# Tile 0 by one-hot products and B by TensorE: a factorization tower on one core

## The chip, the cores and the metric

The kernel runs on one core of a Trainium2 chip. The metric is the time of one execution on the device in microseconds (us), the median of several runs. A difference under 0.3% can't be told from no change.

## The reference

For each of 1024 samples, 24 embedding rows of 16 floats are looked up (`e`, samples x 24 x 16). Three compressed interaction layers follow, then a small dense network:

```
e  = stack(tbl_f[ids[:, f]] for f in 0..23)
X1 = einsum('bfd,bhd,fho->bod', e, e,  W0)     # 24 x 24 pairs, 64 outputs
X2 = einsum('bfd,bhd,fho->bod', e, X1, W1)     # 24 x 64 pairs
X3 = einsum('bfd,bhd,fho->bod', e, X2, W2)     # 24 x 64 pairs
z  = concat(X1.sum(d), X2.sum(d), X3.sum(d))   # 192
h  = concat(z, dense_ctx)                      # 208
y  = relu(relu(h @ W_top1 + b1) @ W_top2 + b2) @ W_top3
```

Of the 24 tables nine have 1000 rows, seven 1250, three 12500 and five 125000.

## The kernel before

A tile is 128 samples (8 tiles), a unit is half a tile (`UNITS` = 16, 1024 columns of sample and dimension). For each unit the kernel forms products `Z` of 128 pairs at a time on VectorE (DVE), and TensorE (PE) contracts each with weights. The first layer has three such products (`cross1`, L327 and L378: `Z` from `A`, the fields spread over 128 partitions, and `C`, the other factor); the second has twelve (`cross2`, L339 and L401: `A` times `B`, a spread X1 that stands in PSUM as `ps_b`, with j = 0..3, three products for each). The third layer is made from sums over d (`turn_x2`, `turn_x0`, `sum_g`), four units at a time, and the dense network (`tower`) is worked on in the slots of the next four units.

GpSimd (POOL) gathers the embedding rows: one indirect DMA for each field of each tile (`gather`, L190), 24 a tile. Tile 0 is gathered without a pause; then POOL waits until the last part of tile 0 is stored (L198), and from tile 1 on every three gathers (`BURST`) have a memset of 768 columns and a wait for it ahead of them (L203 to L205), and a wait on DVE's progress (L207).

SyncE (SP) issues all other DMAs from one queue, in program order. The rows go to a scratch in DRAM (`store_rows`; tile 0 in three parts of 8 fields, L264 to L267, later tiles whole, `store_tile`), and from there come back spread: `load_a` three times a unit, `load_c` twice, 512 KB each. `A` has three buffers, `C` two. ScalarE (ACT) makes the third C from the two loaded ones (`copy_c`), reads out PSUM (`copy_x1` and others), and `copy_b` moves B into PSUM.

Of B, TensorE makes all four for unit 0 and j = 0 for every unit (`make_b`, L388: a product of X1 with a selecting matrix). For units 1 to 15, j = 1 to 3 come by DMA: `load_b` (L247) spreads X1 into `B_sb`, two DMAs for each of three k, and `copy_b` puts each into `ps_b`.

A slot (`slot(u)`) is the work of one unit. The first layer of unit u + 1 stands inside slot u: at n = 6 of its twelve products in slots 0 and 1, and ahead of the first in later slots (`x1_at`). SP's loop over u (L280) issues, in this order: the wait for the stored tile when u is even, C and A of unit u, B of unit u - 1, `store_tile((u + 1) // 2)` when u is odd, the quarters of u, and for u = 3 the weights of the tower. At the start DVE fills constants, waits for A and C of unit 0, and TensorE is kept busy with transposes (`keep_warm`).

Of the kernel before, what the change touches and what calls it, by code (L numbers as in the profile page):

```python
# [22 lines left out]
PAUSE = 768  # L23
# [41 lines left out]
def cin_tower(nc, dense_t, ids, tables, w0a, w0b, w1, w2, wt1, bt1, wt2, bt2, wt3, ident, mask, pick, out):  # L65
# [4 lines left out]
    with ctx:  # L70
# [58 lines left out]
        gathered_part = [sem(f"gathered_part{i}") for i in range(NI)]  # L129
# [57 lines left out]
        def _(pool):
# [8 lines left out]
            for f in range(F):  # L196
                gather(0, f, gathered_part[f // FR])
            pool.wait_ge(part_stored[NI - 1], 16)  # L198
            for t in range(1, TILES):
                if t >= 2:  # L200
                    wait_stored(pool, t - 2)
                for f in range(F):
                    if f % BURST == 0:  # L203
                        pool.memset(pause_sb[:, :], 0.0).then_inc(paused, 1)  # L204
                        pool.wait_ge(paused, (F * (t - 1) + f) // BURST + 1)  # L205

                    after(pool, z_ready, PER_SLOT * (2 * t - 5) + 2 * PER_SLOT * f // F)  # L207
                    gather(t, f, gathered[t % 2])

        @block.sync  # L210
        def _(sp):
# [8 lines left out]
            def store_rows(t, fs, stored):  # L220
                v = x0_dram[t:t + 1, fs, :].rearrange("t f (b d) -> (t b) f d", d=D)
                src = x0_rows[t % 2][:, D * fs.start:D * fs.stop].rearrange("p (f d) -> p f d", d=D)
                sp.dma_start(v, src).then_inc(stored, 16)
# [23 lines left out]
            def load_b(u, k):  # L247
# [4 lines left out]
                if u > 1:  # L252
                    sp.wait_ge(b_copied, (NJ - 1) * (u - 2) + k + 1)
# [119 lines left out]
        def _(pe):  # L373
            def keep_warm(n):
                for _ in range(n):
                    nc.tensor.transpose(ps_tower[:, 0:128], id_sb[:, :], id_sb[:, :])  # L376

# [158 lines left out]
            def slot(u):  # L536
# [311 lines left out]
```

## Time and profile before

| | us |
|---|---|
| median of 3 runs | 413.24 (412.1 to 413.53) |
| the profiled execution | 415.36 |
| its span | 413.6 |
| PE busy | 341.9 (83%) |
| DVE busy | 288.5 (70%) |
| ACT busy | 190.8 (46%) |
| POOL busy | 239.1 (58%) |

The span is the stretch from the first to the last instruction in the profile. Busy time of PE is modelled, since matmuls are pipelined. Of the 40 slices of the span, DVE is busy 2, 0, 0, 1, 3, 9, 3, 1 tenths in slices 1 and on, and 8 or 9 in nearly all later ones; POOL works from the start to about 300 us.

### The profile page before, as it was taken

How to read it: one execution, taken by the hardware profiler on the slowest of the kernel's cores; microseconds unless marked ns; L12 is line 12 of the kernel's file. 1: busy time of each engine (PE TensorE's matmuls, PEld its weight loads, DVE VectorE, ACT ScalarE, POOL GpSimd, SP SyncE). 2: the span in 40 equal slices, each digit the busy share in tenths (PEclk: the TensorE clock that was granted, in tenths of full speed). 3: DMA queues.
4: the chain of work that ended last, by engine and by line, in shares of the span. 5: the costliest groups of instructions: out<-in, count | busy, mean ns of one | idle time of the engine just before them, and what ended most of it. 6: DMA issues, size and time to landing. Idle time of an engine off the chain costs nothing.

```text
span 413.6 us, 6106 instructions
## 1 busy us (share of the span) xinstructions
PE 341.9 (83%) x2296; PEld 149.8 (36%) x2296; DVE 288.5 (70%) x277; ACT 190.8 (46%) x346; POOL 239.1 (58%) x252
## 2 busy tenths in 40 slices
PE   0045899619396799969999999799989999999997
PEld 0044422202041244424443435244434354343465
DVE  2001399319393899888899897889789989898800
ACT  1000025323331674646574756465737565745374
POOL 5775887788878888787788888888820000000000
PEclk9998699958889699989999999899999999999999
DMA  3355956399889997999799989998999799940000
GB/s 103 70 106 115 224 109 156 48 236 238 192 187 233 260 262 142 231 250 250 155 225 239 241 160 226 242 233 155 237 263 266 159 249 252 240 131 32 2 2 2
DMA packets 59263, 73.63 MB, mean 178 GB/s; under 512 B 31489, under 2 KB 36609, under 8 KB 59234
## 3 DMA queue, kind: packets, MB, share of 16 engines
q1 hardware_dynamic: 53090, 71.66, 74.7%
q0 software_dynamic: 6144, 1.59, 3.5%
q8 instruction: 18, 0.29, 0.3%
q14 instruction: 11, 0.09, 0.1%
HBM read 48.05 MB, written 1.58 MB: 120 GB/s over the span
## 4 chain that ended last, share of the span: by engine, by line
PE 44%; DMA 21%; POOL 12%; DVE 12%; issue 6%; ACT 2%; SPq 2%; ACTq 0%; DVEq 0%; POOLq 0%
PE ps_x L370 28%; DMA B_sb<-x_sb 12%; POOL x_rows L191 11%; DVE Z L347 10%; PE ps_tower L370 7%; DMA A<-x_scratch 6%; PE ps_turn L370 4%; PE ps_b L370 3%; DMA x_scratch<-x_rows 2%; PE ps_turn L415 2%; DVE Z L337 2%; POOL pause_sb L204 1%; DMA x_rows<-tbl,ids_sb 1%; PE ps_turn L423 1%; DVE z_q L352 1%
## 5 line engine op out<-in xcount | busy, mean ns | idle before, releaser
L191 POOL DMA_INDIRECT x_rows<-tbl,ids_sb x192 | 196.7, 1025 | 59.2 <-issue 33.6
L347 DVE TENSOR_TENSOR Z<-A,ps_b 128x1024 f32<-128x1024 f32 x192 | 221.3, 1215 | 7.7 <-PE ps_x L370 6.7
L370 PE MATMUL ps_x<-Z,w_sb 128*64 128x512 f32 x768 | 186.2, 605 | 1.3 <-ACT x_sb L623 0.7
L337 DVE TENSOR_TENSOR Z<-A,C 128x1024 f32<-128x1024 f32 x48 | 58.4, 1224 | 89.3 <-DMA A<-x_scratch 38.9
L370 PE MATMUL ps_x<-Z,w0s_sb 128*64 128x512 f32 x192 | 53.5, 676 | 33.5 <-DVE Z L337 33.2
L370 PEld LDWEIGHTS ps_x<-Z,w_sb 128*64 128x64 f32 x768 | 50.0, 138 | 81.5 <-issue 54.9
L618 ACT COPY ps_b<-B_sb 128x1024 f32<-128x1024 f32 x45 | 45.9, 1020 | 32.8 <-DMA B_sb<-x_sb 30.0
L635 ACT ACTIVATE x_diag<-ps_turn,mask_sb 128x192 f32<-128x192 f32 x128 | 50.6, 605 | 10.8 <-PE ps_turn L423 9.1
L204 POOL MEMSET pause_sb<- 128x768 f32 x56 | 42.4, 757 | 3.7 <-DMA x_scratch<-x_rows 3.7
L599 ACT COPY x_sb<-ps_x 128x512 f32<-128x512 f32 x16 | 9.4, 588 | 70.2 <-PE ps_x L370 70.2
L370 PEld LDWEIGHTS ps_x<-Z,w0s_sb 128*64 128x64 f32 x192 | 13.3, 149 | 66.9 <-issue 37.4
L376 PE MATMUL ps_tower<-id_sb 128*128 128x128 f32 x76 | 13.4, 354 | 26.6 <-DMA x_scratch<-x_rows 26.6
L608 ACT COPY C<-C 64x1024 f32<-64x1024 f32 x15 | 15.7, 1044 | 35.5 <-DMA C<-x_scratch 31.6
L370 PEld LDWEIGHTS ps_turn<-x_diag,x_rows 128*64 128x64 f32 x496 | 25.4, 137 | 17.2 <-issue 17.2
L648 ACT COPY G<-ps_turn 128x416 f32<-128x416 f32 x31 | 15.7, 506 | 33.8 <-PE ps_turn L370 33.8
L370 PE MATMUL ps_turn<-x_diag,x_rows 128*64 128x104 f32 x496 | 27.4, 253 | 0.0
L376 PEld LDWEIGHTS ps_tower<-id_sb 128*128 128x128 f32 x76 | 12.3, 188 | 30.1 <-issue 30.1
L370 PE MATMUL ps_b<-x_sb,pick_sb 64*128 64x512 f32 x76 | 21.2, 638 | 0.2 <-ACT x_sb L599 0.2
L415 PE MATMUL ps_turn<-id_sb,x_sb 128*128 128x128 f32 x64 | 11.9, 314 | 7.5 <-ACT x_sb L623 7.5
L609 ACT COPY C<-C 64x1024 f32<-64x1024 f32 x15 | 15.7, 1044 | 0.4
L370 PE MATMUL ps_tower<-h,wt_sb 128*64 128x256 f32 (+1 forms) x112 | 15.5, 379 | 0.4 <-ACT h L718 0.4
L415 PEld LDWEIGHTS ps_turn<-id_sb,x_sb 128*128 128x128 f32 x64 | 7.6, 155 | 21.6 <-ACT x_sb L623 15.0
(48 smaller groups left out, 146.6 us busy)
## 6 DMA issues: line engine op xcount, KB each, us to landing
A<-x_scratch SPq DMA_DIRECT2D x48, 512.0 KB, 13.4
B_sb<-x_sb SPq DMA_DIRECT2D x90, 256.0 KB, 12.7
C<-x_scratch SPq DMA_DIRECT2D x32, 512.0 KB, 14.8
x_rows<-tbl,ids_sb POOLq DMA_INDIRECT x192, 2.8
x_quarters<-x_scratch SPq DMA_DIRECT2D x16, 96.0 KB
x_scratch<-x_rows SPq DMA_DIRECT2D x7, 192.0 KB, 8.8
w_sb<-w SPq DMA_DIRECT2D x2, 384.0 KB, 3.9
C<-x_scratch SPq DMA_DIRECT2D x2, 256.0 KB
```

Source lines behind the costliest of these rows:

```text
L191: pool.indirect_dma_start(out=x0_rows[t % 2][:, f * D:(f + 1) * D], out_offset=None, in_=tables[f], in_offset=bass.IndirectOffsetOnAxis(ap ...
L204: pool.memset(pause_sb[:, :], 0.0).then_inc(paused, 1)
L337: nc.vector.tensor_tensor(Z[s % ZR][:, :], A[u % AS][i][:, :], C[u % 2][i][:, :], ALU.mult).then_inc(z_ready, 1)
L347: nc.vector.tensor_tensor(Z[s % ZR][:, :], A[u % AS][i][:, :], ps_b[j % 2][:, :], ALU.mult)\
L370: return nc.tensor.matmul(out, lhsT, rhs, start=start, stop=stop)
L376: nc.tensor.transpose(ps_tower[:, 0:128], id_sb[:, :], id_sb[:, :])
L415: last = nc.tensor.transpose(ps_turn[:, 128 * k:128 * (k + 1)], x2_sb[:, 128 * k:128 * (k + 1)], id_sb[:, :])
L608: nc.scalar.copy(c[NI - 1][0:64, :], c[1][64:128, :]).then_inc(c_copied, 1)
L609: nc.scalar.copy(c[NI - 1][64:128, :], c[0][0:64, :]).then_inc(c_copied, 1)
L618: nc.scalar.copy(ps_b[(k + 1) % 2][:, :], B_sb[k][:, :]).then_inc(b_copied, 1)
L635: last = nc.scalar.activation(x0_diag[u % 2][:, :, 0:F, b].rearrange("p (h k) f -> p k h f", k=2), ps_turn[:, 0:256].rearrange("p (k f h) ...
L648: nc.scalar.copy(G[:, :, at:at + ROWS_Q].rearrange("p j (k b) -> p k j b", b=RB), bank[:, 0:KB * J3 * RB].rearrange("p (k j b) -> p k j b" ...
```

## The change

Of tile 0, POOL gathers only the fields of the eight large tables (three of 12500 rows, five of 125000). The order of the fields is changed on the host so that these are the first eight; weights and ids are permuted to match. The other 16 fields are two sets of eight small tables. For each set, chunks of 128 table rows (8 chunks for the first set, 10 for the second, `HOT` = 18 in all) are loaded into SBUF, and the ids of tile 0 are loaded spread over 128 partitions (512 KB a set). DVE turns the ids into floats and, for each chunk, compares 1024 ids (8 fields by 128 samples) with the row numbers on the partitions (`is_equal`), which gives ones and zeros in `Z`; TensorE multiplies each field's 128 table rows by them: 8 matmuls a chunk, 16 by 128 outputs, at four column positions of `ps_b`, accumulated over the chunks. ACT copies the result out in four copies a set, TensorE turns it (`turn_small`), ACT copies it into `x0_rows[0]` and stores the set with a DMA of its own queue. The first set is turned after the third chunk of the second.

POOL no longer waits for tile 0's store, gathers tile 1 with no pause, and from tile 2 on has a memset of 288 columns ahead of each gather. TensorE makes B for j = 0 to 3 in units 0 to 3 (`PB` = 4); `load_b` and `copy_b` begin with unit 4. `FIRST` = (6, 6) is the same placing of the first layer as before; `make_b(u + 1, 0)` stays at n = 7. TensorE's start no longer waits for a store. Declarations, the passing of arguments, the order of ScalarE's `slot` (the same with `copy_b` left out for units 1 to 3) and the reshaping on the host are left out here.

```diff
-PAUSE = 768
+PAUSE = 288
...
-BURST = 3
+SETS = 2
+
+FIRST = (6, 6)
+
+PB = 4
...
-    return j + 1 if u == 0 else NJ + u
+    return NJ * u + j + 1 if u < PB else NJ * PB + u - PB + 1
...
+    CR = small_tables.shape[0]
+    HOT = [(k, c) for k in range(SETS) for c in range(chunks[k])]
...
-            for f in range(F):
-                gather(0, f, gathered_part[f // FR])
-            pool.wait_ge(part_stored[NI - 1], 16)
+            for f in range(FR):
+                gather(0, f, first_gathered)
             for t in range(1, TILES):
                 if t >= 2:
                     wait_stored(pool, t - 2)
                 for f in range(F):
-                    if f % BURST == 0:
+                    if t >= 2:
                         pool.memset(pause_sb[:, :], 0.0).then_inc(paused, 1)
-                        pool.wait_ge(paused, (F * (t - 1) + f) // BURST + 1)
+                        pool.wait_ge(paused, F * (t - 2) + f + 1)
 
                     after(pool, z_ready, PER_SLOT * (2 * t - 5) + 2 * PER_SLOT * f // F)
                     gather(t, f, gathered[t % 2])
...
+            sp.dma_start(small_rows_sb[:, :], small_rows).then_inc(small_rows_in, 16)
+            sp.dma_start(mask_sb[:, :], mask).then_inc(mask_in, 16)
+            for k in range(SETS):
+                src = small_ids[k:k + 1, :].to_broadcast([CR, FR * TILE_ROWS])
+                sp.dma_start(small_ids_sb[k][:, :], src).then_inc(small_ids_in[k], 16)
+                at = slice(sum(chunks[:k]), sum(chunks[:k + 1]))
+                sp.dma_start(small_sb[:, at, :, :], small_tables[:, at, :, :]).then_inc(small_in[k], 16)
...
-                if u > 1:
-                    sp.wait_ge(b_copied, (NJ - 1) * (u - 2) + k + 1)
+                if u > PB:
+                    sp.wait_ge(b_copied, (NJ - 1) * (u - 1 - PB) + k + 1)
...
+            sp.wait_ge(first_gathered, 16 * FR)
+            store_rows(sp, 0, slice(0, FR), part_stored[0])
             for i in range(NI):
-                sp.wait_ge(gathered_part[i], 16 * FR)
-                store_rows(0, slice(FR * i, FR * (i + 1)), part_stored[i])
                 sp.wait_ge(part_stored[i], 16)
...
                 if u == 2:
-                    for k in range(NJ - 1):
-                        load_b(u - 1, k)
                     store_tile(1)
...
-                if u > 2:
+                if u > PB:
                     for k in range(NJ - 1):
                         load_b(u - 1, k)
...
+            for k in range(SETS):
+                nc.vector.memset(x0_small[k][:, :], 0.0).then_inc(small_ids_ready, 1)
+            dve.wait_ge(small_rows_in, 16)
+            for n, (k, c) in enumerate(HOT):
+                if c == 0:
+                    dve.wait_ge(small_ids_in[k], 16)
+                    nc.vector.tensor_copy(small_ids_f32[k][:, :], small_ids_sb[k][:, :]).then_inc(small_ids_ready, 1)
+                    dve.wait_ge(small_ids_ready, SETS + k + 1)
+                after(dve, hot_used, n - ZR + 1)
+                nc.vector.tensor_scalar(Z[n % ZR][0:CR, :], small_ids_f32[k][:, :], small_rows_sb[:, c:c + 1],
+                                        None, ALU.is_equal).then_inc(hot_ready, 1)
...
-                    if u == 0 or j == 0:
+                    if u < PB or j == 0:
                         dve.wait_ge(b_made, made_b(u, j))
                     else:
-                        dve.wait_ge(b_copied, (NJ - 1) * (u - 1) + j)
+                        dve.wait_ge(b_copied, (NJ - 1) * (u - PB) + j)
...
+            def turn_small(k):
+                pe.wait_ge(ident_in, 16)
+                pe.wait_ge(small_copied, 4 * (k + 1))
+                for half in range(2):
+                    last = nc.tensor.transpose((ps_turn, ps_x2)[k][:, TILE_ROWS * half:TILE_ROWS * (half + 1)],
+                                               x0_small[k][:, TILE_ROWS * half:TILE_ROWS * (half + 1)], id_sb[:, :])
+                last.then_inc(small_turned, 1)
...
+                    if n == 0 and 0 < u < PB:
+                        make_b(u, 1)
                     cross2(u, n)
                     if n == 0 and u == 1:
                         turn_x2(u - 1)
-                    if n in (2, 5) and u == 0:
+                    if n in (2, 5) and u < PB:
                         make_b(u, n // NI + 2)
                     if u > 0 and n in (2, 4):
                         sum_g(u - 1, n // 2 - 1)
                     if n == 7:
                         turn_x0(u)
-                        if u + 1 < UNITS:
-                            make_b(u + 1, 0)
+                    if n == max(x1_at(u) + 1, 7) and u + 1 < UNITS:
+                        make_b(u + 1, 0)
...
-            pe.wait_ge(ident_in, 16)
-            pe.wait_ge(part_stored[1], 16)
+            for n, (k, c) in enumerate(HOT):
+                if c == 0:
+                    pe.wait_ge(small_in[k], 16)
+                pe.wait_ge(hot_ready, n + 1)
+                for f in range(FR):
+                    g, half = f % 4, f // 4
+                    last = mm(ps_b[k][32 * g:32 * g + D, 512 * half:512 * half + TILE_ROWS], small_sb[:, n, f, :],
+                              Z[n % ZR][0:CR, TILE_ROWS * f:TILE_ROWS * (f + 1)], c == 0, c == chunks[k] - 1)
+                last.then_inc(hot_used, 1)
+                if c == 2 and k > 0:
+                    turn_small(0)
+            turn_small(SETS - 1)
             keep_warm(WARM[0])
...
+            act.wait_ge(small_ids_ready, SETS)
+            for k in range(SETS):
+                act.wait_ge(hot_used, sum(chunks[:k + 1]))
+                for g in range(4):
+                    nc.scalar.copy(x0_small[k][32 * g:32 * g + D, :].rearrange("p (h b) -> p h b", h=2),
+                                   ps_b[k][32 * g:32 * g + D, :].rearrange("p (h b) -> p h b", h=2)[:, :, 0:TILE_ROWS])\
+                        .then_inc(small_copied, 1)
+                act.wait_ge(small_turned, k + 1)
+                nc.scalar.copy(x0_rows[0][:, FR * D * (k + 1):FR * D * (k + 2)].rearrange("p (f d) -> p f d", d=D),
+                               (ps_turn, ps_x2)[k][:, 0:2 * TILE_ROWS].rearrange("p (f e) -> p f e", e=32)[:, :, 0:D])\
+                    .then_inc(small_ready, 1)
+                act.wait_ge(small_ready, k + 1)
+                store_rows(act, 0, slice(FR * (k + 1), FR * (k + 2)), part_stored[k + 1])
...
+    rows = [a[f"tbl_{f}"].shape[0] for f in range(F)]
+    by_size = sorted(range(F), key=lambda f: rows[f])
+    sets = [by_size[:FR], by_size[FR:SETS * FR]]
+    order = by_size[SETS * FR:] + sets[0] + sets[1]
+    cr = 128
+    chunks = [-(-max(rows[f] for f in fs) // cr) for fs in sets]
+    small_tables = np.zeros((FR, sum(chunks) * cr, D), np.float32)
+    for k, fs in enumerate(sets):
+        at = cr * sum(chunks[:k])
+        for n, f in enumerate(fs):
+            small_tables[n, at:at + rows[f]] = a[f"tbl_{f}"]
```

## Rows read from the trace of the kernel before

**Rows 1.** Windows: stretch, us, busy PE, PEld, DVE, ACT, POOL, granted clock, DMA share, GB/s.

```profile
80.00:150.00 70.00, 44.98 (x220) 14.41 (x222) 42.77 (x39) 24.90 (x40) 57.04 (x60) 0.80 0.95 222
213.25:334.59 121.34, 117.06 (x766) 49.05 (x765) 106.41 (x96) 69.42 (x123) 72.51 (x75) 0.99 0.99 220
```

**Rows 2.** Timeline, the start: start, duration, engine, line, operation [idle before it, releaser].

```profile
2.95 1.08 POOL L191 DMA_INDIRECT x_rows<-tbl,ids_sb  x1 [2.50 <-DMA ids_sb<-ids]
5.93 0.36 DVE L324 TENSOR_TENSOR w0s_sb<-w_sb,w0m_sb 128x192 f32<-128x192 f32 x1
31.85 1.37 POOL L191 DMA_INDIRECT x_rows<-tbl,ids_sb  x1 [0.30 <-issue]
34.69 0.37 SPq L223 DMA_DIRECT2D x_scratch<-x_rows  x1
36.85 0.51 SPq L239 DMA_DIRECT2D C<-x_scratch  x1
41.48 1.23 DVE L337 TENSOR_TENSOR Z<-A,C 128x1024 f32<-128x1024 f32 x1 [9.08 <-DMA C<-x_scratch]
51.64 6.88 DVE L347 TENSOR_TENSOR Z<-A,ps_b 128x1024 f32<-128x1024 f32 x6 [0.59 <-PE ps_b L370]
```

**Rows 3.** Timeline, from tile 1's last gathers to the first layer of unit 2.

```profile
73.28 0.95 POOL L191 DMA_INDIRECT x_rows<-tbl,ids_sb  x1 [0.31 <-issue]
89.82 1.23 DVE L337 TENSOR_TENSOR Z<-A,C 128x1024 f32<-128x1024 f32 x1 [13.73 <-DMA A<-x_scratch]
94.41 1.23 DVE L337 TENSOR_TENSOR Z<-A,C 128x1024 f32<-128x1024 f32 x1 [0.92 <-DMA A<-x_scratch]
```

**Rows 4.** Timeline, from tile 2's last gather to the first layer of unit 4.

```profile
111.69 0.94 POOL L191 DMA_INDIRECT x_rows<-tbl,ids_sb  x1 [0.30 <-issue]
114.03 0.36 SPq L223 DMA_DIRECT2D x_scratch<-x_rows  x1
138.49 1.23 DVE L337 TENSOR_TENSOR Z<-A,C 128x1024 f32<-128x1024 f32 x1 [0.96 <-DMA A<-x_scratch]
```

**Rows 5.** Timeline, last gathers of tiles 3, 4, 7; last first-layer products of units 6, 8, 14.

```profile
148.55 0.94 POOL L191 DMA_INDIRECT x_rows<-tbl,ids_sb  x1 [0.30 <-DVE Z L347]
176.88 1.23 DVE L337 TENSOR_TENSOR Z<-A,C 128x1024 f32<-128x1024 f32 x1 [1.06 <-DMA A<-x_scratch]
186.95 0.95 POOL L191 DMA_INDIRECT x_rows<-tbl,ids_sb  x1 [0.31 <-issue]
218.12 1.23 DVE L337 TENSOR_TENSOR Z<-A,C 128x1024 f32<-128x1024 f32 x1 [1.09 <-DMA A<-x_scratch]
300.28 1.98 POOL L191 DMA_INDIRECT x_rows<-tbl,ids_sb  x1 [0.31 <-issue]
340.35 1.23 DVE L337 TENSOR_TENSOR Z<-A,C 128x1024 f32<-128x1024 f32 x1 [0.76 <-DMA A<-x_scratch]
```

**Rows 6.** Timeline, POOL and DVE in slot 0, where the first layer of unit 1 stands.

```profile
58.43 3.49 DVE L337 TENSOR_TENSOR Z<-A,C 128x1024 f32<-128x1024 f32 x3
58.55 1.91 POOL L191 DMA_INDIRECT x_rows<-tbl,ids_sb  x1 [0.30 <-issue]
61.49 1.26 POOL L191 DMA_INDIRECT x_rows<-tbl,ids_sb  x1 [0.27 <-POOL pause_sb L204]
65.25 0.75 POOL L204 MEMSET pause_sb<- 128x768 f32 x1
```

**Rows 7.** Timeline, prices on TensorE and ScalarE.

```profile
34.72 1.97 PE L376 MATMUL ps_tower<-id_sb 128*128 128x128 f32 x16
44.67 3.68 PE L376 MATMUL ps_tower<-id_sb 128*128 128x128 f32 x16
56.19 1.13 PE L370 MATMUL ps_b<-x_sb,pick_sb 64*128 64x512 f32 x4
74.60 0.88 PE L370 MATMUL ps_turn<-x_diag,x_rows 128*64 128x104 f32 x16
176.56 0.54 ACT L667 COPY z<-ps_tower 64x128 f32<-64x128 f32 x2
```

More of the change, by code:

```diff
@@ L84, in cin_tower @@
         first_sb = sb("first_sb", [128, RB])
+        small_sb = sb("small_sb", [CR, len(HOT), FR, D])
+        small_rows_sb = sb("small_rows_sb", [CR, max(chunks)])
+        small_ids_sb = [sb(f"small_ids_sb{k}", [CR, FR * TILE_ROWS], mybir.dt.int32) for k in range(SETS)]
+        small_ids_f32 = [sb(f"small_ids_f32_{k}", [CR, FR * TILE_ROWS]) for k in range(SETS)]
+        x0_small = [sb(f"x0_small{k}", [128, 2 * TILE_ROWS]) for k in range(SETS)]
         pause_sb = sb("pause_sb", [128, PAUSE])
@@ L128, in cin_tower @@
         ids_in = sem("ids_in")
-        gathered_part = [sem(f"gathered_part{i}") for i in range(NI)]
+        first_gathered = sem("first_gathered")
+        small_rows_in = sem("small_rows_in")
+        small_in = [sem(f"small_in{k}") for k in range(SETS)]
+        small_ids_in = [sem(f"small_ids_in{k}") for k in range(SETS)]
         gathered = [sem(f"gathered{p}") for p in range(2)]
@@ L182, in wait_stored, with store_rows @@
                 engine.wait_ge(x0_stored[t % 2], 16 * ((t + 1) // 2))
+        def store_rows(queue, t, fs, stored):
+            v = x0_dram[t:t + 1, fs, :].rearrange("t f (b d) -> (t b) f d", d=D)
+            src = x0_rows[t % 2][:, D * fs.start:D * fs.stop].rearrange("p (f d) -> p f d", d=D)
+            queue.dma_start(v, src).then_inc(stored, 16)
         block = ctx.enter_context(nc.Block())
@@ L218, in _ @@
             sp.dma_start(w1_sb[:, :, :, :], w1).then_inc(w1_in, 16)
[L220 to L223, printed above, removed]
             def store_tile(t):
                 sp.wait_ge(gathered[t % 2], 16 * F * ((t + 1) // 2))
-                store_rows(t, slice(0, F), x0_stored[t % 2])
+                store_rows(sp, t, slice(0, F), x0_stored[t % 2])
             def rows_of(u, at, n):
@@ L731, in slot @@
                     copy_x2(u - 1)
-                if 2 <= u < UNITS - 1:
+                if x1_at(u) == 0 and u + 1 < UNITS:
                     copy_x1(u + 1)
@@ L744, in slot @@
                     copy_g(u - 1, 0)
-                    copy_b(u, 2)
+                    if u >= PB:
+                        copy_b(u, 2)
                     copy_g(u - 1, 1)
-                if u == 1:
-                    copy_c(2)
-                if u < 2:
+                if u > 0 and x1_at(u) > 0:
+                    copy_c(u + 1)
+                if 0 < x1_at(u) <= NP2 // 2:
                     copy_x1(u + 1)
-                elif u + 2 < UNITS:
+                if x1_at(u) == 0 and x1_at(u + 1) == 0 and u + 2 < UNITS:
                     copy_c(u + 2)
@@ L765, in slot @@
                     copy_y(g - 1)
-                if u + 1 < UNITS:
+                if x1_at(u) > NP2 // 2:
+                    copy_x1(u + 1)
+                if PB <= u + 1 < UNITS:
                     copy_b(u + 1, 0)
-                if u == 1:
-                    copy_c(3)
+                if x1_at(u) > 0 and x1_at(u + 1) == 0:
+                    copy_c(u + 2)
             act.wait_ge(mask_in, 16)
             nc.scalar.copy(first_sb[:, :], mask_sb[:, :])
+            act.wait_ge(small_ids_ready, SETS)
[11 more added lines that the diff above has]
+                store_rows(act, 0, slice(FR * (k + 1), FR * (k + 2)), part_stored[k + 1])
             copy_x1(0)
@@ L813 @@
                 w0b[g, :, i] = w0[(FR * i + g) % F, FR * i:FR * (i + 1)]
-    w1 = a["L0_rec_W1"].reshape(NI, FR, HR, NJ, H).transpose(2, 1, 0, 3, 4)
-    w2 = a["L0_rec_W2"].reshape(F // 2, 128, H).transpose(1, 0, 2)
+    w1 = a["L0_rec_W1"].reshape(F, H, H)[order].reshape(NI, FR, HR, NJ, H).transpose(2, 1, 0, 3, 4)
+    w2 = a["L0_rec_W2"].reshape(F, H, H)[order].reshape(F // 2, 128, H).transpose(1, 0, 2)
     wt1 = a["W_top1"]
@@ L842 @@
     out = nc.dram_tensor("y", (1, BATCH), F32, kind="ExternalOutput").ap()
-    cin_tower(nc, ap["dense_t"], ap["ids"], [ap[f"tbl_{f}"] for f in range(F)], ap["w0a"], ap["w0b"],
-              ap["w1"], ap["w2"], (ap["wt1_z1_dense"], ap["wt1_z2_z3"]), ap["bt1"], ap["wt2"], ap["bt2"],
+    cin_tower(nc, ap["dense_t"], ap["ids"], [ap[f"tbl_{f}"] for f in order], ap["small_ids"], ap["small_tables"],
+              ap["small_rows"], chunks, ap["w0a"], ap["w0b"], ap["w1"], ap["w2"], (ap["wt1_z1_dense"], ap["wt1_z2_z3"]), ap["bt1"], ap["wt2"], ap["bt2"],
               ap["wt3"], ap["ident"], ap["mask"], ap["pick"], out)
```

21 lines of the change are left out of this document (15 added, 6 removed).

## The prediction

> **What bounds the kernel now.** I read the windows by stretch first, since the shares of the whole span mix stages. Between 213.25 and 334.59 us, six slots, PE is busy 117.06 of 121.34 us and the DMA share is 0.99: a slot takes 20.2 us there, and PE and the DMA engines fill it. Between 80 and 150 us PE is busy only 44.98 of 70 us and DVE 42.77 [rows 1]. So the room is in the first 150 us, and the timeline says who takes it.
>
> At the start nothing is multiplied until 51.64 us, when the second layer of unit 0 begins [rows 2]. Tile 0's 24 gathers stand one behind another on POOL, 23 steps from 2.95 to 31.85, 1.257 us a step; the last part is stored from 34.69, and C is asked for at 36.85, so it landed 2.16 us after the issue [rows 2]. From there to 51.64 are 14.8 us of loads, three products, their read-out and the first B.
>
> Then tile 1. POOL waited for tile 0's store and pauses, and its 24th gather begins at 73.28. DVE stands idle 13.73 us for A of unit 2 and finishes that unit's first layer at 94.41 + 1.23 = 95.6, 21.4 us after POOL's last gather ended at 74.2 [rows 3]. Tile 2 is the same: the last gather ends at 112.6, the first layer of unit 4 at 139.7, 27.1 us later [rows 4]. That chain (gather, landing, store, and behind the store in SP's order the quarters and the tower's weights, then C and A) is what sets the early time. Tile 3: gather ends at 149.5, first layer of unit 6 at 178.1, 28.6 us later [rows 5]. Tile 4: 187.9 and 219.3, 31.4 us [rows 5]. From there on POOL gets ahead: its last gather of all begins at 300.28, while unit 14's first layer ends at 341.6 [rows 5], 39.3 us after the gather's end, so the late tiles wait less for POOL than for SP's order and full queues.
>
> **The change, part by part.** I put the end of the first layer of unit 4 (139.7 before) and of unit 6 (178.1 before) in the middle, since both ends of the change meet there, and work out each from two sides: from the gathers, and from the compute.
>
> Gathers. 32 gathers now run without a pause: 2.95 + 31 x 1.257 + 0.95 = 42.9 us. Added to this is what DVE takes from POOL. In slot 0, three DVE products of two SBUF operands take 3.49 us in one run, and the two gathers beside them take 1.91 and 1.26 us against 1.08 or 0.95 elsewhere [rows 2, 3, 6]: 0.96 + 0.31 = 1.27 us lost, 0.36 us for each us of such DVE work. The three products of unit 0 and three of unit 1 cost 1.3 us or a little more. The 18 comparisons and two conversions are operations that no row shows. Nearest is the product of 1024 columns, 1.23 us [rows 2]; it bounds them above (20 x 1.23 = 24.6 us); below it is the product of 192 columns, 0.36 us [rows 2], 7.2 us for 20. Whether they hold POOL up is open: nothing at the lower end, 24.6 x 0.36 = 8.9 us at the upper. I take 4 us, between them. Tile 1's last gather then ends at 42.9 + 1.3 + 4 = 48.2 instead of 74.2, with 44 and 53 as the ends.
>
> The Trainium skill (GPSIMD Engine Reference, Specifications) says that POOL's SBUF interfaces are shared with VectorE and contend with it in a two-port mode or with two SBUF inputs; the gathers beside the products show the second case, at 0.36 us lost per us. Its page VectorE: DVE Perf Modes (The perf-mode tier table) gives a single-source fp32 operation in SBUF such a mode, 1227 ns for 2048 columns. By the two together a comparison would be an estimated 0.69 us, and 20 of them would hold POOL up for 5 us, 1 us more than I take. It speaks against the change, but only by that much.
>
> From tile 2 on a gather has its own pause. A pause of 768 columns is 0.75 us [rows 6], and 0.27 us pass before the next gather (the idle in the row at 61.49). Scaled down, 288 columns are 0.28 us, with a fixed part 0.35 us; a step is 0.32 + 0.27 + 0.95 = 1.54 us, and 24 make 37.0, against 8 x (0.76 + 0.27 + 3 x 0.95 + 2 x 0.30) = 35.8 before. With the 2 us that DVE's products take from each tile (tile 2 took 112.6 - 74.2 = 38.4, tile 3 took 36.9) it is 39.0 a tile. So tile 2's last gather ends at 87.2, tile 3's at 126.2, tile 7's at 282.
>
> From gather to product. Tile 2's 27.1 us stay: the store, quarters and the tower's eight weight DMAs are in SP's queue as before. That gives 87.2 + 27 = 114.2 for unit 4. Tile 3's 28.6 us lose some of their crowding, since the six B DMAs of unit 3 are no longer behind it; I take 26, so 152 for unit 6.
>
> Compute. Where DVE isn't starved it needs 12 second-layer products at 1.147 us (6.88 / 6) [rows 2], three first-layer ones in 3.49 [rows 6], and 0.6 for the sum of X1: 17.9 us a unit; with one handover I take 18.5 in slots 1 to 3. From the first second-layer product (U0) to the end of unit 4's first layer are two slots and a bit: 17.6 + 17.9 + 18.5 + 3.5 = 57.5 us. So compute alone has unit 4 there at U0 + 57.5, and the gathers decide as long as U0 is under 114.2 - 57.5 = 56.7.
>
> The new start. The first id set is SP's fourth DMA, 2.1 us in; 512 KB of C landed 4.6 us after the issue (36.85 to 41.48) [rows 2], so DVE begins at about 7 and ends its 20 operations between 7 + 7.2 = 14 and 7 + 24.6 = 32 us. PE has 8 matmuls a chunk, 16 records. If they run beside one another as the pairs of the 104-column group do (16 records in 0.88 us [rows 7]), a chunk is 0.9 us, and under DVE's upper price; if four run at once, half of it, 18 x 0.44 = 8 us behind the first at 9, so not before 17. I take PE's 0.9: 9 + 16 = 25. Behind the last chunk come four copies on ACT (0.27 each, from two in 0.54), two transposes (0.25), one more copy (0.3) and the store (2.2): 3.9 us [rows 7, 2]. The second set is in DRAM between 21 and 36, at 29 by the value taken, against 36.85 before; the eight gathers and set one are earlier. U0 follows 14.8 us later: 36 to 51, and 44 as taken. The stall removed at the start is thus worth 0 to 15 us by itself, and nothing of it counts while the gathers decide: that is the cover of all the 18 comparisons and 144 matmuls, and it is gone above 56.7.
>
> B by TensorE. Nine more `make_b` at 1.13 us [rows 7] are 10.2 us of PE in slots 1 to 3. PE's share of such a slot: 15 contractions of about 0.86, 4 x 1.06 for B, and about 2.3 for the turns and sums, 19 us at most if nothing overlaps; it lies beside DVE's 17.9, in a stretch where PE was idle a third of the time [rows 1]. I count 0.6 us a slot, which is in the 18.5. What goes is 18 DMAs of 256 KB (some 20 us of DMA time at the 222 GB/s of rows 1), nine ACT copies, and ACT's wait for them that held back `copy_c` behind it in its queue. It costs SP nothing.
>
> Sum. Unit 4: 114.2 instead of 139.7, 25.5 us. Unit 6 from compute: 114.2 + 14.4 (rest of slot 3) + 19.4 (slot 4) + 3.5 = 151.5; from the gathers 152. Gain 26. From there on the pair of slots takes what it took, 40.9 us mean (163.5 / 4 for units 6 to 14) [rows 5], since PE and the DMA engines bind and B is loaded again; the gathers need 39.0 a tile and don't bind: tile 7 ends 282 + 27 = 309, unit 14 is due at 341.6 - 26 = 315.6. So 26 us stay to the end. 415.36 - 26 = 389.4 for an execution like the profiled one, and since that one lies 2.1 us over the median of the runs, 387 for the median.
>
> **The rivals.** One, the start decides after all (0.13). If the matmuls of a chunk don't overlap at all, each of its 16 records costs what a 128-column transpose does, 0.123 us (1.97 / 16) [rows 7]: 18 x 16 x 0.123 = 35.4 us, begun at 9, U0 = 9 + 35.4 + 3.9 + 14.8 = 63, unit 4 at 120.6, gain 19: 394. For it: no row shows four column positions. Against it: the pairs of the 104-column row. Two, the loop behind is freed too (0.17). If the pairs shrink from 40.9 to 39 because POOL, now 26 us ahead, no longer delays stores, it gives 4 x 1.9 = 7.6 more: 379. For it: DVE still waits for A in late rows (0.76 to 1.09) [rows 5]. Against it: DMA share 0.99 and PE at 96% [rows 1].
>
> Three, the other sign (0.05): the one-hot matmuls serial and at half the clock. At 44.67 sixteen transposes took 3.68 us, 0.23 each, and PE is idle before this work begins [rows 7]. 18 x 16 x 0.23 = 66 us; U0 = 9 + 66 + 18.7 = 94, unit 4 at 151.5, 12 us later than before: 425. It decides from U0 = 139.7 - 57.5 = 82, which is 3.0 us a chunk. Four, the change doesn't do what it says (0.03): POOL's progress wait, or its share of the ring, keeps tile 1 as late as before, and what is left is B by PE, worth nothing where tile 1 is awaited: 412. What it waits for (L207) is a negative count in tile 1, so I give it little.
>
> **How the numbers follow.** The forecast, 387, has 0.62; its own range is 382 to 392 from the ends of the lock (4 and 9 us against 4 taken is -4 to +5). The range 378 to 397 takes in rivals one and two for the most part and leaves out some 0.18. Faster by over 0.3% (what can be told from no change) 0.93, within 0.02, slower 0.05.
>
> **What would show it.** Right: tile 1's last gather ends at 44 to 53 and the store is issued within 4 us; the first second-layer product between 36 and 51; DVE's wait for A of unit 2 under 3 us, for unit 4 still there with 5 to 10 us; slots 1 to 3 at 18 to 19 us apart from it; pairs of slots at 40 to 42 us from unit 6 on. Wrong: a chunk over 1.3 us; gathers over 1.5 us in tile 0 and 1; PE behind DVE in slots 1 to 3; or pairs of slots under 40 us with POOL ahead.

## The result, and the profile after

| | us |
|---|---|
| before, median of 10 runs | 413.35 (411.45 to 415.04) |
| changed, median of 10 runs | 387.48 (385.14 to 390.05) |
| ratio, 95% interval | 0.9382 (0.935 to 0.9413) |
| changed, profiled execution and its span | 387.09 and 385.2 |

The medians include executions in a slower state of the chip where there were any, and the ratios leave them out.

The forecast was 387. The time is right; what holds the late slots at their length is not what the prediction said, and two terms were out by several us each in opposite directions. The table sets the milestones side by side ("first layer" is the end of the third `cross1` product of that unit, worked out from the start and length of its group on DVE).

| us | before | forecast | changed |
|---|---|---|---|
| last one-hot matmul ends | - | 25 | 21.6 |
| second layer of unit 0 begins | 51.6 | 44 | 44.2 |
| tile 1's gathers end | 74.2 | 48.2 | 45.5 |
| first layer of unit 2 | 95.6 | - | 76.1 |
| tile 2's gathers end | 112.6 | 87.2 | 85.4 |
| first layer of unit 4 | 139.7 | 114.2 | 112.4 |
| tile 3's gathers end | 149.5 | 126.2 | 125.8 |
| first layer of unit 6 | 178.1 | 152 | 150.1 |
| tile 7's gathers end | 302.3 | 282 | 288.2 |
| first layer of unit 14 | 341.6 | 315.6 | 313.4 |

Between the profiled executions 27.3 us of the 28.4 of span are there at unit 4's first layer; the ten slots up to unit 14's take 201.0 us against 201.9.

The first view is the timeline of the changed kernel's start, in the columns of [rows 2]. In L346 stand the comparisons, in L406 the one-hot matmuls, in L838 the copies of `ps_b`.

```profile
7.39 0.69 DVE L343 CAST small_ids_f<-small_ids_sb 128x1024 f32<-128x1024 int32 x1 [5.97 <-DMA small_ids_sb<-small_ids]
8.12 5.39 DVE L346 TENSOR_SCALAR Z<-small_ids_f,small_rows_sb 128x1024 f32<-128x1024 f32 x8
...
14.22 6.72 DVE L346 TENSOR_SCALAR Z<-small_ids_f,small_rows_sb 128x1024 f32<-128x1024 f32 x10
...
17.28 4.35 PE L406 MATMUL ps_b<-Z,small_sb 128*16 128x128 f32 x112
...
21.69 1.53 ACT L838 COPY x_small<-ps_b 16x256 f32<-16x256 f32 x4 [4.04 <-PE ps_b L406]
...
22.65 0.55 SPq L263 DMA_DIRECT2D C<-x_scratch  x1
23.24 0.60 SPq L258 DMA_DIRECT2D A<-x_scratch  x1
...
24.28 0.37 ACTq L206 DMA_DIRECT2D x_scratch<-x_rows  x1
...
30.11 0.51 SPq L263 DMA_DIRECT2D C<-x_scratch  x1
...
35.41 1.23 DVE L373 TENSOR_TENSOR Z<-A,C 128x1024 f32<-128x1024 f32 x1 [6.81 <-DMA C<-x_scratch]
```

A comparison takes 0.67 us (6.72 / 10), and TensorE keeps up: seven chunks, 112 records, in 4.35 us. The comparisons are over at 20.9 and the matmuls at 21.6. Then the store of the second set, issued at 24.28, is followed by the request for C only at 30.11: 5.8 us, where the small store of the kernel before landed in 2.2 [rows 2]. The windows of the two stretches (columns of [rows 1]), the changed kernel first:

```profile
24.30:30.10 5.80, 5.80 (x41) 5.46 (x41) 1.23 (x1) 0.00 (x0) 4.32 (x5) 0.78 0.87 189
```

```profile
34.69:36.85 2.16, 1.99 (x18) 1.73 (x16) 0.00 (x0) 0.00 (x0) 0.00 (x0) 1.00 0.29 30
```

The DMA share is 0.87 against 0.29: C and A of the first set, requested at 22.65 and 23.24, are still on their way.

The next is the timeline of the changed kernel around units 2 and 4, DVE's rows and SP's, that answer to [rows 3, 4].

```profile
51.75 0.37 SPq L206 DMA_DIRECT2D x_scratch<-x_rows  x1
55.75 1.21 SPq L263 DMA_DIRECT2D C<-x_scratch  x2
...
74.85 1.23 DVE L373 TENSOR_TENSOR Z<-A,C 128x1024 f32<-128x1024 f32 x1 [3.72 <-ACT C L665]
...
86.80 0.36 SPq L206 DMA_DIRECT2D x_scratch<-x_rows  x1
...
94.07 1.17 SPq L263 DMA_DIRECT2D C<-x_scratch  x2
...
98.68 3.48 DVE L383 TENSOR_TENSOR Z<-A,ps_b 128x1024 f32<-128x1024 f32 x3 [1.05 <-PE ps_b L406]
106.67 1.22 DVE L373 TENSOR_TENSOR Z<-A,C 128x1024 f32<-128x1024 f32 x1 [4.51 <-DMA A<-x_scratch]
108.81 1.23 DVE L373 TENSOR_TENSOR Z<-A,C 128x1024 f32<-128x1024 f32 x1 [0.92 <-DMA A<-x_scratch]
111.13 1.23 DVE L373 TENSOR_TENSOR Z<-A,C 128x1024 f32<-128x1024 f32 x1 [1.10 <-DMA A<-x_scratch]
```

The 13.73 us at unit 2 [rows 3] have become 3.72, for the third C, which ScalarE copies, and not for A. At unit 4, 6.5 us of waiting for A are left. The 1.05 is new: DVE waits for a B that TensorE makes.

Two views of the late part. First, SP's waits from 200 to 345 us, the longest (us in total, times, the longest): the changed kernel,

```profile
SPq L206 <- DMA x_rows<-tbl,ids_sb: 31.9, 3, 13.2
```

and the kernel before in the same stretch:

```profile
SPq L223 <- DMA x_rows<-tbl,ids_sb: 1.4, 1, 1.4
```

The three late stores of the changed kernel wait 31.9 us in all for gathers to land; before, SP came to them when the rows were there. The windows from unit 4's to unit 14's first layer, in the columns of [rows 1], don't tell the two kernels apart so clearly. The changed kernel, then the kernel before:

```profile
112.40:313.40 201.00, 194.69 (x1306) 82.66 (x1308) 177.98 (x161) 115.78 (x208) 145.81 (x209) 0.99 0.94 215
```

```profile
139.70:341.60 201.90, 193.18 (x1292) 82.40 (x1294) 178.82 (x162) 119.32 (x212) 132.23 (x137) 0.98 0.98 222
```

In ten slots PE is idle 6.3 us, where it was idle 8.7; the DMA share has gone from 0.98 to 0.94.

### The profile page after: what moved, and what is told of

It reads as the page before. It is cut to its first block, busy times and chain, and to the rows that moved or that the text cites. A ratio compares the mean times of both kernels' runs of the same rounds, so it can differ in the third digit from the quotient of the medians.

```text
span 385.2 us, 6926 instructions
## 1 busy us (share of the span) xinstructions
PE 355.2 (92%) x2624; PEld 158.0 (41%) x2624; DVE 301.8 (78%) x299; ACT 185.2 (48%) x347; POOL 235.1 (61%) x324
## 4 chain that ended last, share of the span: by engine, by line
PE 58%; DMA 23%; DVE 12%; ACT 2%; issue 2%; SPq 1%; DVEq 0%; ACTq 0%
PE ps_x L406 35%; DMA A<-x_scratch 12%; DVE Z L383 8%; PE ps_b L406 8%; PE ps_tower L406 7%; DMA B_sb<-x_sb 7%; PE ps_turn L406 4%; PE ps_turn L459 2%; DVE Z L346 2%; DVE Z L373 2%; DMA x_scratch<-x_rows 2%; DMA C<-x_scratch 1%; DMA small_ids_sb<-small_ids 1%; PE ps_turn L467 1%; PE ps_tower L412 1%
## 5 line engine op out<-in xcount | busy, mean ns | idle before, releaser
L215 POOL DMA_INDIRECT x_rows<-tbl,ids_sb x176 | 184.1, 1046 | 52.7 <-POOL pause_sb L227 33.1
L406 PE MATMUL ps_x<-Z,w_sb 128*64 128x512 f32 x768 | 184.2, 598 | 0.7 <-DVE Z L383 0.5
L373 DVE TENSOR_TENSOR Z<-A,C 128x1024 f32<-128x1024 f32 x48 | 58.1, 1223 | 44.6 <-DMA A<-x_scratch 20.4
L406 PEld LDWEIGHTS ps_x<-Z,w_sb 128*64 128x64 f32 x768 | 49.2, 136 | 80.1 <-issue 53.4
L406 PE MATMUL ps_x<-Z,w0s_sb 128*64 128x512 f32 x192 | 48.9, 627 | 11.0 <-DVE Z L373 10.8
L227 POOL MEMSET pause_sb<- 128x288 f32 x144 | 50.8, 353 | 0.2
L674 ACT COPY ps_b<-B_sb 128x1024 f32<-128x1024 f32 x36 | 36.9, 1026 | 14.5 <-DMA B_sb<-x_sb 12.5
L406 PEld LDWEIGHTS ps_turn<-x_diag,x_rows 128*64 128x64 f32 x496 | 25.2, 137 | 17.7 <-issue 17.7
L406 PE MATMUL ps_b<-x_sb,pick_sb 64*128 64x512 f32 x112 | 31.4, 641 | 0.2 <-ACT x_sb L655 0.2
L406 PEld LDWEIGHTS ps_x<-Z,w0s_sb 128*64 128x64 f32 x192 | 12.6, 139 | 41.9 <-issue 22.9
L406 PE MATMUL ps_turn<-x_diag,x_rows 128*64 128x104 f32 x496 | 27.5, 253 | 0.0
L406 PE MATMUL ps_b<-Z,small_sb 128*16 128x128 f32 x288 | 11.8, 314 | 9.6 <-DVE Z L346 9.4
L406 PE MATMUL ps_tower<-h,wt_sb 128*64 128x256 f32 (+1 forms) x112 | 15.5, 379 | 0.4 <-ACT h L774 0.4
L459 PE MATMUL ps_turn<-id_sb,x_sb 128*128 128x128 f32 x64 | 11.0, 296 | 4.3 <-ACT x_sb L679 4.1
L406 PEld LDWEIGHTS ps_tower<-G,w_sb 128*64 128x64 f32 x240 | 12.1, 137 | 6.2 <-issue 5.9
```

The lines of the kernel that those rows point to most:

```text
L215: pool.indirect_dma_start(out=x0_rows[t % 2][:, f * D:(f + 1) * D], out_offset=None, in_=tables[f], in_offset=bass.IndirectOffsetOnAxis(ap ...
L406: return nc.tensor.matmul(out, lhsT, rhs, start=start, stop=stop)
L459: last = nc.tensor.transpose(ps_turn[:, 128 * k:128 * (k + 1)], x2_sb[:, 128 * k:128 * (k + 1)], id_sb[:, :])
L674: nc.scalar.copy(ps_b[(k + 1) % 2][:, :], B_sb[k][:, :]).then_inc(b_copied, 1)
```

## The experiments

Each run is set against the kernel before on its own chip; the ratios (95% interval) are what may be compared across jobs, since that kernel's own median went from 413.35 to 415.74 us.

| run | median us | ratio | unit 4 | unit 14 |
|---|---|---|---|---|
| the changed kernel | 387.48 | 0.9382 (0.935 to 0.9413) | 112.4 | 313.4 |
| gather_only | 404.71 | 0.9773 (0.9726 to 0.982) | 129.7 | 329.3 |
| b_pe_only | 410.28 | 0.9905 (0.9832 to 0.9978) | 137.5 | 336.9 |
| b_dma | 399.88 | 0.9637 (0.9589 to 0.9685) | 123.5 | 327.2 |
| b_dma_sf | 394.79 | 0.9536 (0.942 to 0.9651) | 118.3 | 318.8 |
| hot8 | 387.48 | 0.9365 (0.9281 to 0.9449) | 115.6 | 314.3 |
| hot20 | 398.22 | 0.9652 (0.9537 to 0.9767) | 125.1 | 320.1 |
| pool8 | 399.81 | 0.9656 (0.9545 to 0.9766) | 121.2 | 327.7 |
| pause432 | 398.96 | 0.9619 (0.9557 to 0.968) | 113.1 | 324.2 |
| pause16 | 375.76 | 0.9105 (0.9033 to 0.9176) | 107.8 | 298.3 |
| nopause | 379.13 | 0.9139 (0.9086 to 0.9193) | - | - |
| pb3_p16 | 378.9 | 0.9136 (0.9067 to 0.9206) | 108.4 | 306.0 |
| pb8_p16 | 388.36 | 0.9367 (0.9317 to 0.9417) | 107.5 | 312.9 |

The last two columns are the ends of the two units' first layers in the profiled execution, from the same kind of rows as above; they are not given for nopause.

**The gather order alone (gather_only).** The kernel before, with this in POOL's program:

```diff
-            pool.wait_ge(part_stored[NI - 1], 16)
             for t in range(1, TILES):
...
-                    if f % BURST == 0:
+                    if t >= 2:
```

> The kernel before with only POOL's order changed: no wait for tile 0's store, no pause in tile 1, a pause of 288 columns ahead of each gather from tile 2 on; tile 0 is still gathered whole and B comes by DMA. Theory: tile 1's last gather ends at 33 + 30 = 64, unit 2's first layer at 86, tile 2's gathers at 104, unit 4's first layer at 131, 402 to 406 us. Rival (the start at 51.6 us is what counts): 409 to 413.

Tile 1's gathers ended at 64.3, unit 2's first layer at 89.7, tile 2's gathers at 105.4, unit 4's first layer at 129.7; 404.71 us. The theory holds within 4 us at each milestone. The new order of the gathers (tile 1 earlier, a pause ahead of each later gather) is worth 2.3% with the start of multiplication where it was.

**B by TensorE alone (b_pe_only).** The kernel before with `PB = 4` and the branches of the change that go with it (`make_b`, `load_b`, `copy_b`).

> The kernel before with nothing changed but B of units 1 to 3 made by TensorE. Theory (the gathers decide): tile 1's last gather stays at 74, unit 4's first layer at 137 to 140, 409 to 413 us. Rival (DMA traffic decides): the store and the loads of tile 2 come 4 us or more earlier, 403 to 408.

410.28 us, ratio 0.9905. Tile 1's gathers ended at 73.6, unit 2's first layer at 95.7 as before, unit 4's at 137.5, 2.2 us earlier. The theory holds, at the upper end of its effect: where the gathers are late, B by TensorE is worth about 1%.

**B by DMA in the changed kernel (b_dma).**

```diff
-PB = 4
+PB = 1
...
                 if u == 2:
+                    for k in range(NJ - 1):
+                        load_b(u - 1, k)
                     store_tile(1)
...
-                if u > PB:
+                if u > 2:
                     for k in range(NJ - 1):
                         load_b(u - 1, k)
```

> The changed kernel with B of units 1 to 3 spread by DMA and copied by ScalarE again (PB = 1). Theory (unit 4 is set by tile 2's gathers, B by TensorE only fills waiting time): tile 2's gathers end at 85 to 87, unit 4's first layer within 3 us of 112.4, 387 to 391 us. Rival (the 18 DMAs and ScalarE's waits for them matter once the gathers are early): unit 4's first layer 5 us or more later, 393 to 398.

The rival was right in kind, and the effect is larger than the 393 to 398 us it gave: 399.88 us, ratio 0.9637, and unit 4 at 123.5, 11.1 us late, although tile 2's gathers ended at 85.8 against 85.4. Tile 1's store left at 64.4, where the changed kernel has 51.75: the loads of unit 1's B stand ahead of it in SP's queue and wait for an X1 that isn't there yet (SP waits 19.7 us for ScalarE's copy of it). Beside gather_only, this run also says what the one-hot start is worth with B by DMA: 0.9637 against 0.9773, 1.4%. What it is worth with B by TensorE, no run isolates.

**The same with the store first (b_dma_sf).** The three added lines go behind `store_tile(1)`.

> The changed kernel with B of units 1 to 3 by DMA again, and the six loads of unit 1 put behind tile 1's store in SyncE's queue; in the run b_dma they stood ahead of it and the store left at 64.4 us in place of 51.8. Theory (that order made most of the 12 us): the store leaves at 52, unit 2's first layer ends at 79 to 82, 389 to 394 us. Rival (the DMA traffic of B and ScalarE's waits for it made it): 397 to 400.

394.79 us, just over the theory's 389 to 394. The store left at 51.46, as said, but its order made some 5 of the 12 us (unit 4 is 5.2 us earlier than in b_dma) and not most of them. The rest is at tile 2, as SP's timeline of this run shows:

```profile
51.46 0.37 SPq L206 DMA_DIRECT2D x_scratch<-x_rows  x1
...
84.72 4.03 SPq L280 DMA_DIRECT2D B_sb<-x_sb  x6
91.46 0.36 SPq L206 DMA_DIRECT2D x_scratch<-x_rows  x1
91.87 5.92 SPq L285 DMA_DIRECT2D x_quarters<-x_scratch  x1
...
101.77 1.20 SPq L263 DMA_DIRECT2D C<-x_scratch  x2
```

and SP's waits from 84 to 92 us:

```profile
SPq L206 <- DMA x_rows<-tbl,ids_sb: 2.7, 1, 2.7
```

Tile 2's gathers had ended at 84.9 here, but the store leaves at 91.46, against 86.80. Unit 2's six B loads stand ahead of it and are issued by 88.75; for the last 2.7 us SP waits for the gathered rows to land, beside those loads. Then the quarters take 5.92 us to issue against 2.02; C of unit 4 is asked for at 101.77 against 94.07, 7.7 us later, and unit 4's first layer is 5.9 us later. The store itself waited for the rows in the end, and not for its turn. How much of the rest is the queue's order and how much the six loads' traffic, these runs don't separate.

**Cover of the one-hot work (hot8, hot20).** The changed kernel, with 8 or 19 of these ahead of the first conversion:

```diff
                     dve.wait_ge(small_ids_in[k], 16)
+                    for _ in range(8 if k == 0 else 0):
+                        nc.vector.memset(idle_sb[:, :], 0.0).then_inc(idled, 1)
```

> The changed kernel with eight memsets of 1024 columns on VectorE ahead of the first conversion of ids, some 9 us. Theory (the one-hot work has cover until unit 4's first layer, 6.8 us of waiting there and 3.7 at unit 2): the second layer of unit 0 begins at 53 in place of 44.2, unit 4's first layer stays within 1.5 us of 112.4, 386 to 390 us. Rival (the start decides): 394 or more.

> The same with nineteen memsets, some 21 us, twice the cover. Theory: the second layer of unit 0 begins at 65, and 21 - 10.5 = 10 us reach unit 4's first layer; 396 to 399 us. Rival (the start decides in full): 407 to 409. Second rival (later stages take up part of it): under 394.

With eight, the second layer of unit 0 began at 54.33, 10.1 us later, and the time was 387.48 with a ratio of 0.9365: nothing of it reached the end. But 3.2 us did reach unit 4's first layer, over the 1.5 expected. DVE's timeline of hot8 shows unit 2's wait as long as before, and unit 4 without one, so the cover there was used up:

```profile
84.90 1.23 DVE L380 TENSOR_TENSOR Z<-A,C 128x1024 f32<-128x1024 f32 x1 [3.85 <-ACT C L672]
...
109.87 2.35 DVE L390 TENSOR_TENSOR Z<-A,ps_b 128x1024 f32<-128x1024 f32 x2
112.13 3.49 DVE L380 TENSOR_TENSOR Z<-A,C 128x1024 f32<-128x1024 f32 x3
```

The 3.2 us are 0.9 by unit 14: the later stages took them up. With nineteen, the second layer began at 63.5 (19.3 later), unit 4 was 12.7 late (10 expected) and unit 14 6.7; the median is 398.22, within the forecast, with runs spread from 394.8 (the profiled one) to 400.95. The cover is there, but it is the 6.5 us at unit 4 alone: 10.1 - 3.2 = 6.9 us were covered with eight memsets and 19.3 - 12.7 = 6.6 with nineteen. The expectations had added the 3.7 us of unit 2. That wait is for a copy of ScalarE that stands behind other work of the same slots, so it moved with the start: unit 2's first layer ended at 86.1 in hot8 and 95.7 in hot20, 10.0 and 19.6 us later than 76.1, the whole delay.

**POOL held back (pool8).** The changed kernel with 13 memsets and waits between tile 0's gathers and tile 1's.

> The changed kernel with 13 pauses of 0.62 us put on POOL between tile 0's gathers and tile 1's, 8 us in all; nothing else. Theory (the gathers set the time from unit 2 to unit 14): unit 2's and unit 4's first layers and the end come 7 to 9 us later, 394 to 397 us. Rival (from unit 6 on SP's order and the full DMA queues set the pace, as the prediction had it, and take up part of a delay): under 4 us, 388 to 391.

399.81 us, over the theory's range. The dose was larger than meant: POOL's timeline of this run has

```profile
13.69 9.80 POOL L224 MEMSET pause_sb<- 128x288 f32 x13
23.76 0.95 POOL L216 DMA_INDIRECT x_rows<-tbl,ids_sb  x1 [0.27 <-POOL pause_sb L224]
```

13 memsets, 9.1 us busy by the lines of this run, 0.70 each in the mean and 0.76 in the median, and not 0.35: most stand beside the comparisons. Tile 1's gathers ended at 56.3, 10.8 us later, unit 4 8.8 and unit 14 14.3 us later. By the ratios the end is some 12 us later (0.9656 against 0.9382). So it followed POOL's delay in full, and the rival, under 4 us, is out.

**The pace of the gathers (pause432, pause16, nopause).** The changed kernel with `PAUSE` 432, with 16, and with the memset and its wait taken out.

> The changed kernel with pauses of 432 columns in place of 288: by the pauses measured (0.35 us at 288, 0.11 at 16) 0.13 us more a gather, 3.0 us a tile. Theory (the gathers pace every pair of slots of the changed kernel): tiles 43.5 us apart, tile 7's gathers end 18 us later, 402 to 408 us. Rival (TensorE and the DMA engines set the pair of 40.8): at most 6 us, 388 to 394.

> The changed kernel with pauses of 16 columns in place of 288. Theory (the gathers still set the pace in the late tiles too, 40.5 us a tile): a step falls from 1.57 to about 1.33 us, the gathers of tile 2 end 5 to 6 us earlier, the pairs of slots fall from 40.8 us to 39 or 39.5 until TensorE binds; 378 to 383 us. Rival (PE and the DMA engines set the pair): unit 4 comes up to 5 us earlier, the pairs lengthen and give it back; 385 to 388. Second rival (pauses protect the loads from the gathers' small packets): A of a unit lands later than 15 us after its issue, 388 or more.

> The changed kernel with no memset and no wait for it on POOL at all. Theory (with pauses of 16 columns the gathers were already ahead and TensorE had no idle time from unit 4 to unit 14): a tile takes 31 to 32 us, unit 14's first layer and the end stay where they are with 16 columns, 372 to 377 us. Rival (gathers at full rate crowd the DMA engines): DVE waits for A again, 379 or more. Second rival (still paced): 370 or less.

This settles the late part. The table has the memset's mean, the distance of the tiles' gathers (tile 7's end minus tile 1's, by 6), and the pair of slots (unit 14's first layer minus unit 4's, by 5):

| | memset us | tile us | pair us |
|---|---|---|---|
| pause432 | 0.473 | 42.8 | 42.2 |
| changed (288) | 0.353 | 40.5 | 40.2 |
| pause16 | 0.125 | 34.8 | 38.1 |

The pair follows the tile from 42.2 to 40.2 and stops following at 38.1. What stops it is in the windows of pause16, from its unit 4's to its unit 14's first layer:

```profile
107.80:298.30 190.50, 190.50 (x1290) 81.47 (x1290) 177.66 (x160) 115.48 (x206) 117.66 (x203) 1.00 0.98 228
```

PE is busy 190.50 of 190.50 us. pause16 is the fastest kernel here, 375.76 us, below the 378 to 383 of its theory, which had the pairs at 39 or more: of the 15.1 us at unit 14, 4.6 are there at unit 4 and 10.5 come after it. pause432 fell short of what was expected (398.96 for 402 to 408) since 144 columns cost 0.12 us a gather and the tiles grew by 2.3 us, not 3.0. Without any pause the time was 379.13, over the 372 to 377 of its theory; the intervals of the two ratios overlap, so whether the last 16 columns and the wait protect anything, as its rival has it, stays open.

**How many B for TensorE, with the gathers out of the way (pb8_p16, pb3_p16).** `PAUSE = 16` and `PB` 8 or 3.

> Pauses of 16 columns, and TensorE makes every B of the first eight units (PB = 8). Theory (TensorE binds from unit 4 on when the gathers are out of the way): 12 more products for B at 1.06 us on a full TensorE, 12 to 14 us more than with PB = 4, 387 to 391 us. Rival (it is the DMA engines that bind at 0.98 share): no more than 376.

> Pauses of 16 columns, B of units 0 to 2 by TensorE (PB = 3). Theory (TensorE binds from slot 3 on, and unit 3's three B take 3.2 us of it): 372 to 376 us if the six loads of unit 3 hide. Rival (the loads of unit 3 stand ahead of a store or of C and A in SyncE's queue and cost more than TensorE gains): 377 to 382.

With 8 it is 388.36, 12.6 us more by the medians and some 11 by the ratios (0.9367 against 0.9105), for 12 more products at 1.06 us. From unit 4's to unit 8's first layer, the four slots that have them, pb8_p16 takes 87.9 us and pause16 76.1: 11.8 us, 0.98 a product. PE's row in the window from 150 to 190 us of pb8_p16 says that it isn't the DMA engines (0.53):

```profile
150.00:190.00 40.00, 40.00 (x246) 15.48 (x242) 30.87 (x28) 15.25 (x28) 26.95 (x50) 1.00 0.53 115
```

With 3 it is 378.9, in the range of the rival: unit 4 at 108.4, unit 6 at 147.8 against 144.2. But the intervals of the two ratios overlap, and these milestones are from one execution each, the slowest of pb3_p16 and the fastest of pause16. All that is shown is that three products fewer on TensorE gave no gain that can be told from nothing.

## Why the prediction was right or wrong

**The frame held.** The first layer of unit 4 was set by tile 2's gathers (112.4 for 114.2), and the 27 us from the last gather to it stayed (27.0). The new start had cover, as said, but half of what the prediction gave it. It had the second layer's start free to slip to 56.7, U0 + 57.5 being unit 4's first layer by compute alone. Without the wait for A that stretch measures 112.4 - 6.5 - 44.2 = 61.7 us (61.3 in hot8, 61.6 in hot20), so the gathers decide only up to about 51. The 4 us are mostly the 3.7 us of waiting for the third C at unit 2, which the sum has at nothing. Beyond the cover all of the delay reached unit 4 in hot20, and 6.7 of its 12.7 us unit 14. The gathers before unit 4 were 1.8 us better than forecast.

**The price of DVE on POOL** was taken too high. Tile 1 ended at 45.5, 2.6 us over the 42.9 without any hindrance; the prediction had 5.3. These gathers of the changed kernel stand beside conversion and comparisons, and at the end alone:

```profile
6.88 1.32 POOL L215 DMA_INDIRECT x_rows<-tbl,ids_sb  x1 [0.31 <-issue]
...
12.64 1.02 POOL L215 DMA_INDIRECT x_rows<-tbl,ids_sb  x1 [0.30 <-issue]
...
22.05 0.95 POOL L215 DMA_INDIRECT x_rows<-tbl,ids_sb  x1 [0.30 <-issue]
```

Seven of eleven lose 0.07 us, the others 0.11 to 0.37. The rule that I set beside it (the Trainium skill, GPSIMD Engine Reference, Specifications: POOL's SBUF interfaces contend with two-port instructions of VectorE) is right in kind, by these rows and by pool8's memsets at 0.70 us. The other page, the Trainium skill's VectorE: DVE Perf Modes (The perf-mode tier table), gave an estimate of 0.69 us for a comparison, and the row has 0.67. But carried over from two-operand products, 0.36 us lost per us, the size was more than three times too large for a gather: from 6.88 to 22 us they lose about 1.4 us in 13.6 us of such DVE work, 0.10 per us.

**The start** came out at 44.2 for 44 by two misses that cancel: the comparisons cost 0.67 us and PE kept up with them where 0.9 were counted, so the last chunk is done 3.4 us earlier, and the second set's store took 5.8 us to land where 2.2 were counted. The prediction took the price of nearly idle DMA engines (share 0.29), and here C and A of the first set, two loads of 512 KB requested 1 to 1.6 us ahead of the store, fill them (0.87). The first set's store, issued at 17.68 between two such requests (17.54 and 18.21), took 5.0 us as well. That these two stores are on ScalarE's queue isn't enough to make them slow: in hot20, with no such loads beside it, the first set's store took 2.2 us.

```profile
40.35 0.40 ACTq L208 DMA_DIRECT2D x_scratch<-x_rows  x1
...
42.57 0.55 SPq L265 DMA_DIRECT2D C<-x_scratch  x1
```

But in hot8 it took 4.1 us at a DMA share of 0.27, so the two loads may not be the whole of it.

**B by TensorE was counted at nothing but 0.6 us a slot, and that step failed, though the sum came out.** The sum kept tile 2's 27 us as before, and put down the B loads' absence as costing SP nothing. With the gathers early, B of unit 2 would have stood just ahead of tile 2's store: b_dma has unit 4 at 123.5 and b_dma_sf at 118.3, not 112.4. So the 27 us stay only because B goes, and the prediction kept them without seeing that. Alone the edit is worth 1% (b_pe_only); in the changed kernel it is worth 2.6% (0.9382 against 0.9637) in the order of the kernel before, and 1.6% (against 0.9536) with tile 1's store put first. Both halves were in the diff; what was missed is that the cover of the B loads, SP waiting for gathers anyway, was what the other half took away.

**A slot with B by TensorE** was 18.8 us for slot 2 as said (83.37 to 102.16), and 20.4 for slot 3 without its waits for A (102.16 to 129.04, less 6.5); there DVE waits 0.90 and 1.52 us for `ps_b`.

**From unit 6 on: the size was right and the reason wrong.** The prediction had PE and the DMA engines hold a pair of slots at 40.9 us with the gathers, at 39.0 a tile, not binding. The pair was 40.2 from unit 4 on and 40.8 from unit 6 on, the stretch of the forecast, but the gathers came at 40.5 a tile and did bind: SP waits 31.9 us for them late, and pause432, pause16 and pool8 move the pair or the end with them. The tile was mis-sized in two terms: a pause of 288 columns is 0.353 us and not 0.32, 0.8 us a tile, and the gather's mean is 1.046 with what DVE takes, 2.3 us a tile over 0.95 where 2 were counted. The last 0.4 us are in the waits between them. What PE allows is 38.1. In the kernel before, a pair took as long for another reason, which is not the gathers: SP's stores there waited for the rows only 1.4 us after 200 us, and POOL was 39 us ahead at unit 14 [rows 5]. Nor was it TensorE alone, idle 8.7 us in ten slots; what it was, no run here shows. The freed loop, rival two, didn't come, as POOL's new pace closed in place of it; pause16 is what rival two would have looked like, 376 for its 379.

Rivals one, three and four are excluded by the rows of the start and of tile 1: 0.62 us a chunk on PE (4.35 / 7), second layer at 44.2, tile 1 at 45.5.

**The signs.** Two of the signs came out the other way. Tile 1's store was issued 6.2 us after the last gather's end (51.75), not within 4; and TensorE was behind VectorE in slots 2 and 3, by 1.05, 0.90 and 1.52 us, which stands among the signs of being wrong. There is a slip too: 387 less the 4 us taken for the comparisons is 383, not the 382 at the lower end of its own range.

## What to carry to other kernels

When a producer's start is moved earlier, read again every queue entry that used to be hidden behind its lateness: here the B loads of three units cost 1% before, and 2.6% once the rows were early. A pace that is only just slower than the consumer's (39.0 worked out, 40.5 measured, against 38.1) looks like the consumer's own limit; vary it by one small constant in both directions before believing either. And the distance between the two cases stood in the profile after: a store's wait for its data, where the same wait was nearly nil before.

## What the runs showed of the hardware that was not expected

- A comparison of 1024 fp32 columns against a value per partition starts every 0.67 us on VectorE, where a product of two tiles of that size, one of them in PSUM, takes 1.15 (6.88 / 6 in [rows 2]).
- TensorE did 128x16 by 128x128 fp32 matmuls at four column positions at no more than 0.62 us for eight (4.35 / 7), and was waiting for VectorE at that.
- A memset of 288 columns on GpSimd took 0.353 us alone and 0.76 beside such comparisons (median of pool8's 13); an indirect gather there grew from 0.95 to 1.02, once to 1.32.
- The quarters' load took 5.92 us to issue behind six B loads and a store, and 2.02 in the changed kernel, behind a store alone.
- A store of 64 KB landed in 2.2 us with the DMA share at 0.29, and in 5.0 and 5.8 us beside two loads of 512 KB.
